# A third set of probabilities and a new order of all steps in a two-layer attention kernel

**Trace summary.** How to read it: one execution, slowest core, us unless ns; L and a number is a source line. 1 busy time by engine, 2 the same in 40 slices (tenths; PEclk the granted TensorE clock), 3 DMA queues, 4 the chain that set the end, 5 groups by cost and what they waited for, 6 DMA issues and landing times.

```text
span 382.4 us, 6437 instructions; the slowest of 8 cores (366.0 to 382.4 us)
## 1 busy us (share of the span) xinstructions
PE 351.4 (92%) x2280; PEld 157.6 (41%) x2280; DVE 295.5 (77%) x513; ACT 234.3 (61%) x358; POOL 145.0 (38%) x137
## 2 busy tenths in 40 slices
PE   4699996999999999999999999899899669988986
PEld 1325342223323333323355334354455336665562
DVE  7153679898998698999898889878966556899833
ACT  1322216557667788888896977579896615675532
POOL 3351337109000142235244461455355324764520
PEclk9655559899999999999999999999999969998989
DMA  6108804922000002000230041003600320000011
GB/s 156 28 21 125 103 1 68 123 22 81 4 1 2 0 4 84 0 23 21 51 90 1 4 114 27 2 1 81 140 3 3 74 51 3 0 2 2 1 55 56
DMA packets 16320, 15.55 MB, mean 41 GB/s; under 512 B 6640, under 2 KB 12704, under 8 KB 16288
## 3 DMA queue, kind: packets, MB, share of 16 engines
q1 hardware_dynamic: 15568, 15.14, 19.8%
q10 hardware_dynamic: 720, 0.00, 0.1%
HBM read 1.76 MB, written 1.05 MB: 7 GB/s over the span
## 4 chain that ended last, share of the span: by engine, by line
PE 75%; DVE 12%; issue 3%; SPq 2%; DMA 2%; ACT 2%; ACTq 2%; POOL 1%; POOLq 0%; DVEq 0%
PE o_ps L1111 14%; PE st L1095 12%; PE mxs L1072 10%; DVE mx_half L1371 6%; PE misc L975 5%; DVE dw L1400 3%; PE mxs L1064 3%; PE st L975 3%; SPq L768 2%; PE misc L943 2%; PE st L882 2%; PE st L1064 2%; PE misc L1072 2%; PE misc L937 2%; PE st L887 1%
## 5 line engine op out<-in xcount | busy, mean ns | idle before, releaser
L866 POOL TENSOR_TENSOR dw<-dw,dw_product 128x448 f32<-128x448 f32 (+3 forms) x93 | 106.0, 1149 | 162.5 <-ACT dw_product L1243 126.6
L1196 ACT ACTIVATE probs<-st 128x1024 f32<-128x1024 f32 x128 | 127.0, 1023 | 50.7 <-PE st L1095 40.3
L1371 DVE TENSOR_REDUCE mx_half<-mxs 128x1 f32<-128x512 f32 x200 | 131.0, 682 | 31.0 <-PE st L1064 18.4
L1400 DVE SCALAR_TENSOR_TENSOR dw<-padded,w_dw_sb,dw 128x448 f32<-128x448 f32 (+3 forms) x107 | 78.8, 772 | 6.3 <-POOL dw L866 5.7
L1095 PE MATMUL st<-q_stack,k_stack 99*128 99x512 bf16 (+1 forms) x320 | 75.2, 338 | 3.5 <-ACT probs L1196 1.8
L1072 PE MATMUL mxs<-k_stack,q_stack 96*128 96x512 bf16 x186 | 66.5, 387 | 2.8 <-DVE mx_half L1371 2.3
L1111 PE MATMUL o_ps<-probs,v_sb 128*32 128x512 f32 (+1 forms) x640 | 68.7, 522 | 0.0
L1243 ACT ACTIVATE dw_product<-padded,w_dw_sb 128x448 f32<-128x448 f32 (+3 forms) x93 | 58.7, 657 | 5.3 <-POOL dw L866 5.3
L1095 PEld LDWEIGHTS st<-q_stack,k_stack 99*128 99x128 bf16 x320 | 28.9, 98 | 38.0 <-issue 12.1
L1072 PEld LDWEIGHTS mxs<-k_stack,q_stack 96*128 96x128 bf16 x186 | 17.6, 98 | 55.2 <-DVE mx_half L1371 39.6
L1371 DVE TENSOR_REDUCE mx_half<-misc 128x1 f32<-128x512 f32 x33 | 22.5, 682 | 2.2 <-PE misc L1072 2.2
(11 more groups left out here) (223 smaller groups left out, 394.1 us busy)
## 6 DMA issues: line engine op xcount, KB each, us to landing
q_stack<-dw SPq DMA_DIRECT2D x48, 64.0 KB, 2.6
k_stack<-dw SPq DMA_DIRECT2D x24, 128.0 KB, 5.4
k_stack<-padded SPq DMA_DIRECT2D x32, 81.0 KB, 2.1
k_stack<-padded SPq DMA_DIRECT2D x16, 126.0 KB, 2.3
k_stack<-padded SPq DMA_DIRECT2D x16, 72.0 KB, 2.1
x_all<-in_x SPq DMA_DIRECT2D x4, 256.0 KB, 6.5
out<-x_all SPq DMA_DIRECT2D x4, 256.0 KB, 2.0
q_stack<-mx_part SPq DMA_DIRECT2D x18, 4.0 KB
```

Source lines behind the costliest of these rows:

```text
L866: pool.tensor_tensor(acc, acc, dw_product[:, adds % PRODUCTS, 0:n], ALU.add).then_inc(pool_adds, 1)
L1196: act.activation(probs[:, s % 2, heads, :], st[:, heads, :], ACT.Exp, scale=SCALE).then_inc(probs_ready, 1)
L1371: dve.tensor_reduce(mx_half[:, g % 2, at, kh:kh + 1], banks[COUNT.bank[step]], AX.X, ALU.max).then_inc(mx_taken, 1)
L1400: ins = dve.scalar_tensor_tensor(out=acc, in0=taps_of(b, c, t, tap), scalar=w, in1=acc, op0=ALU.mult, op1=ALU.add)
```

**Timings so far.**

- time, median of 2 runs: 382.88 us (382.1 to 383.67)
- profiled execution: 384.15 us, span of its slowest core 382.4 us
- spans of cores 0 to 7: 376.2, 366.0, 378.7, 380.2, 382.4, 373.7, 373.8, 371.3 us
- busy on core 4, TensorE (PE): 351.4 us (92%)
- VectorE (DVE): 295.5 us (77%)
- ScalarE (ACT): 234.3 us (61%)
- GpSimd (POOL): 145.0 us (38%)
- exponentials on ScalarE: 128 x 1023 ns, 127.0 us
- weighings on TensorE: 640 matmuls, 68.7 us
- scores on TensorE: 320 matmuls, 75.2 us

**Task.**

```python
# layer 1: x is (16, 128, 32, 32); s = 1024 positions, 8 heads of 16
qkv = xs @ W_proj + b_proj
q, k, v = jnp.split(qkv.reshape(b, s, HEADS, 48), 3, axis=-1)
w = jax.nn.softmax(jnp.einsum('bshd,bthd->bsth', q, k) * SCALE, axis=2)
res = jnp.einsum('bsth,bthd->bshd', w, v).reshape(b, s, 128)
out = res @ W_out + b_out + xs
# layer 2: qkv of 384 channels, and a 5x5 depthwise and grouped 1x1 convolution of it
qkv = _conv(x, w_qkv)
agg = _conv(_conv(qkv, w_dw, groups=384, pad=2), w_pw, groups=48)
qkv = jnp.concatenate([qkv, agg], axis=1)
# relu on q and k, v padded with a row of ones, heads of 8 channels
vk = jnp.einsum('bhdn,bhen->bhde', v, k)
out = jnp.einsum('bhde,bhen->bhdn', vk, q)
out = out[:, :, :-1] / (out[:, :, -1:] + EPS)
return x + _conv(out.reshape(B, -1, H, W), w_proj)
```

**Change tried.**

- A slot's probabilities now go to one of three sets. The third lies in two buffers that the second layer uses only later: l_raw of image 1 and q_agg. An exponential now waits for the weighing of three slots ago, not of two slots ago.
- The steps that fill those two buffers (aq, and rnum of image 1) wait until all weighings are done.
- In the front the wide projections (qf, kf) come ahead of k and q, and the first maxima come earlier.
- The order of all steps is new; in places the weighings of two slots stand close together. Which taps go to VectorE and which to GpSimd changes for some.

The diff, cut to its core:

```diff
@@ -170,154 +170,156 @@
 
 SCHEDULE = """
 # Front.
-k.0.0 kf.0.0 load_x.0 load_x.1 fills.0 qf.0.0 v.0.1 mx*5 q.0.0 mx*3 load_rest mx k.0.1 mx*2 kf.0.1 v.0.0 mx*4 v.1.1
-mx*2 load_stack.0.1.0 mx*5 load_stack.0.1.k w_qkv.0.0 q.0.1 mx*4 k.1.0 load_stack.0.0.0 mx*3 w_proj.0.0 mx*4 v.1.0 mx
-mxT.0.0 load_stack.0.0.k mx k.1.1 mx_rows.0 mx*2 load_stack.1.1.k beff.0.0 mx*3 fills.1 mx q.1.0
+qf.0.0 fills.0 load_x.0 kf.0.0 k.0.0 mx*2 load_x.1 mx load_rest mx q.0.0 mx*2 load_stack.0.1.0 mx*2 k.0.1 mx*4 kf.0.1
+load_stack.0.1.k v.0.0 load_stack.0.0.k mx*5 v.0.1 mx*4 q.0.1 load_stack.0.0.0 mx*3 w_qkv.0.0 w_proj.0.0 mx*2 v.1.1
+mx*2 k.1.0 mx*2 mx_rows.0 mx*5 mxT.0.0 mx*2 k.1.1 beff.0.0 mx*2 v.1.0 fills.1 q.1.0 mx*3
 # Slot 0.
-scores mx q.1.1 mx scores
+scores q.1.1 scores mx*2 load_stack.1.0.k
 # Slot 1.
-scores load_stack.1.0.k mx*3 scores mx weigh pw_full mx
+scores mx*3 pw_full scores weigh padding load_stack.1.1.k mx
 # Slot 2.
-scores load_stack.0.0.1 load_conv_w mx*2 scores weigh mx conv_w
+scores mx load_stack.0.0.1 scores mx*2 weigh mx_rows.1 mx*2 load_conv_w
...
 # Behind all attention.
-dve.1.0.0 osum.1.5 dve.1.1.0 o_wide.8 den.1.5 dve.1.0.0 clear o_copy.9 dve.1.0.2 dve.1.0.0 conv.1.8 load_conv.3
-pool.1.1.0 o_wide.9 dve.1.1.0 wout.1.2 pool.1.1.0 anm.0.1 dve.1.1.0 lift.1.0 dve.1.0.0 lift.1.3 dve.1.1.0 pool.1.1.0*2
-dve.1.1.0 pool.1.1.1 dve.1.0.0*2 lift.1.7 lift.1.1 pool.1.0.0 lift.1.5 lift.1.6 pool.1.1.0 dve.0.1.0 qkv.1.2 dve.1.1.0
...
+dve.0.0.2 osum.1.5 dve.1.1.0 den.1.4 den.1.5 dve.1.1.0 o_copy.9 dve.1.0.2 wout.1.2 pool.1.1.0 dve.1.1.0 o_wide.9
+dve.1.1.0 pool.1.0.2 anm.0.0 pool.1.0.0 qkv.1.2 pool.1.0.0 pool.1.1.0 dve.1.0.0 pool.1.1.0*2 anm.0.3 anm.0.1 lift.1.2
+lift.1.5 dve.1.2.0 pool.1.1.0 dve.0.1.0 pool.1.0.0 lift.1.6 dve.1.0.0 conv.1.8 load_conv.3 pool.1.2.0 dve.1.1.0
...
@@ -686,15 +688,22 @@
             image = conv_stack(BUILT, i % STACK_ROWS)[:, i // STACK_ROWS, :].rearrange("p (y x) -> p y x", x=PW)
             return image[:, :, PAD:PAD + SIDE]
 
+        def probs_of(s, i):
+
+            if s % 3 < 2:
+                return probs[:, s % 3, SETS[i][0]:SETS[i][-1] + 1, :]
+            return (l_raw[:, 1, :] if i == 0 else q_act[1][:, :]).rearrange("p (h n) -> p h n", n=HALF)
+
         def pairs(s, i):
 
             g, j = SLOT_LIST[s]
+            weights = probs_of(s, i)
             if width(g) == HALF:
-                return [(j, h, st[:, h, :], probs[:, s % 2, h, :]) for h in SETS[i]]
+                return [(j, h, st[:, h, :], weights[:, h - SETS[i][0], :]) for h in SETS[i]]
             kt, said = 2 * j + i, []
             for h in range(QUAD):
                 bank, columns = SETS[i][h // 2], slice(h % 2 * 256, h % 2 * 256 + 256)
-                said.append((kt, h, st[:, bank, columns], probs[:, s % 2, bank, columns]))
+                said.append((kt, h, st[:, bank, columns], weights[:, h // 2, columns]))
             return said
 
         def weighed(s):
@@ -1145,6 +1154,7 @@
                     act.wait_ge(stack_cleared, 1)
                     ins = act.copy(lifted(i), grid(src[:, 0:rows_in(b, PIECES[b] - 1) * SIDE]))
                 if name == "aq":
+                    act.wait_ge(pv_done, ALL_SLOTS)
                     ins = act.activation(q_act[1][:, half(i)], src, ACT.Relu)
                 if name in ("rnm", "anm"):
                     act.wait_ge(pads_ready, 1)
@@ -1159,6 +1169,8 @@
                         ins = act.copy(w[:, n].rearrange("p (h d) -> p h d", d=DH + 1)[:, :, 0:DH],
                                        src[:, tile(n)].rearrange("p (h d) -> p h d", d=DH))
                 if name == "rnum":
+                    if b:
+                        act.wait_ge(pv_done, ALL_SLOTS)
                     ins = act.copy(l_raw[:, b, half(i)], src)
                 if name == "anum":
                     if b:
@@ -1191,9 +1203,9 @@
 
                     _, s, i = step
                     heads = slice(SETS[i][0], SETS[i][-1] + 1)
-                    need(act, pv_done, s - 1)
+                    need(act, pv_done, s - 2)
                     act.wait_ge(st_full, len(SETS) * s + i + 1)
-                    act.activation(probs[:, s % 2, heads, :], st[:, heads, :], ACT.Exp, scale=SCALE).then_inc(
+                    act.activation(probs_of(s, i), st[:, heads, :], ACT.Exp, scale=SCALE).then_inc(
                         probs_ready, 1)
                 elif kind == "o_copy":
```

More of the change, by code:

```diff
@@ L176 @@
+mx*2 k.1.0 mx*2 mx_rows.0 mx*5 mxT.0.0 mx*2 k.1.1 beff.0.0 mx*2 v.1.0 fills.1 q.1.0 mx*3
 # Slot 0.
-scores mx q.1.1 mx scores
+scores q.1.1 scores mx*2 load_stack.1.0.k
 # Slot 1.
-scores load_stack.1.0.k mx*3 scores mx weigh pw_full mx
+scores mx*3 pw_full scores weigh padding load_stack.1.1.k mx
 # Slot 2.
-scores load_stack.0.0.1 load_conv_w mx*2 scores weigh mx conv_w
+scores mx load_stack.0.0.1 scores mx*2 weigh mx_rows.1 mx*2 load_conv_w
 # Slot 3.
-scores mx_rows.1 mx w_pw.0.0 scores mx*2 weigh mx
+scores*2 w_pw.0.0 mx weigh mx
@@ L184 @@
 # Slot 4.
-scores mx scores mx*3
+scores mx*2 scores mx*2
 # Slot 5.
-scores mx weigh mx scores mx*3 weigh load_stack.0.1.1
+scores mx weigh mx*3 scores mx
 # Slot 6.
-scores mx mxT.0.1 weigh mx scores load_stack.1.0.0 mx
+scores conv_w mx weigh mxT.0.1 weigh scores mx*2
 # Slot 7.
-scores mx*2 scores mx*2 weigh mx*2
+scores mx*2 scores mx weigh mx*3
 # Slot 8.
-scores mx scores mx o_copy.0 weigh mx
+scores*2 mx o_copy.0 weigh load_stack.0.1.1 mx
 # Slot 9.
-scores*2 osum.0.0 mx*2 weigh mx*2 den.0.0 weigh o_wide.0 mx
+scores mx*2 o_wide.0 scores load_stack.1.0.0 mx*2
@@ L196 @@
 # Slot 10.
+scores osum.0.0 mx weigh mx*2 den.0.0 weigh mx*2 scores mx
+# Slot 11.
 scores mx*2 scores mx*2
-# Slot 11.
-scores mx scores mx*2 weigh mx*2
 # Slot 12.
-scores*2 mx*3 weigh
+scores weigh mx*2 scores mx*2
 # Slot 13.
-scores mx*2 scores mx*2 weigh mx mxT.0.2
+scores mx mx_rows.2 weigh mx scores mx*2 weigh mx
 # Slot 14.
-scores mx scores mx
+scores mxT.0.2 scores mx
 # Slot 15.
-scores mx*2 weigh scores mx*2 padding weigh mx*2
+scores mx*3 scores mx weigh mx*3
 # Slot 16.
-scores mx scores mx o_copy.1 mx weigh mx
+scores*2 mx weigh mx*3 weigh mx o_copy.1
@@ L210 @@
 # Slot 17.
-scores mx mx_rows.2 scores mx osum.0.1 o_wide.1 mx
+scores o_wide.1 mx osum.0.1 scores mx*2 weigh den.0.1 mx
 # Slot 18.
-scores mx weigh*2 mx den.0.1 scores mx*2 wout.0.0 mx*2
+scores mx weigh mx*2 wout.0.0 scores mx*2
 # Slot 19.
-scores qkv.0.0 pool.0.0.0 mx weigh scores mx pool.0.0.0 qkv.0.2 mx
+scores qkv.0.0 mx*2 pool.0.0.0 scores weigh mx qkv.0.2 dve.0.0.0
 # Slot 20.
-scores mx scores mx pool.0.0.0 rnm.0.0 mx*2 weigh mx*2 dve.0.0.0
+scores mx*2 pool.0.0.0 rnm.0.0 scores mx*2
@@ L218 @@
 # Slot 21.
-scores qkv.0.4 pool.0.0.0 scores mx pool.0.0.0*2 mx weigh mxT.0.3 mx*2 mx_rows.3 weigh
+scores weigh mx*2 pool.0.0.0 qkv.0.4 scores mx
 # Slot 22.
-scores mx scores mx dve.0.0.0 mx
+scores mxT.0.3 weigh mx*2 weigh mx_rows.3 dve.0.0.0 mx pool.0.0.0 scores mx rnm.0.1 mx
 # Slot 23.
-scores rnm.0.1 scores mx*2 pool.0.0.0 weigh mx*3
+scores*2 mx*3 weigh pool.0.0.0
 # Slot 24.
-scores*2 weigh mx pool.0.0.0 o_copy.2 mx
+scores mx*3 scores dve.0.0.0 weigh mx o_copy.2 mx*2
 # Slot 25.
-scores*2 mx load_stack.1.0.1 mx*2 weigh mx
+scores weigh scores mx*2
@@ L228 @@
 # Slot 26.
-scores o_wide.2 mx scores osum.0.2 mx*2 weigh mx
+scores osum.0.2 mx scores o_wide.2 mx pool.0.0.0 mx weigh mx
 # Slot 27.
-scores mx pool.0.0.0 den.0.2 mx scores load_stack.1.1.0 mx pool.0.0.1 mx
+scores mx load_stack.1.0.1 load_stack.1.1.0 pool.0.0.0 den.0.2 mx scores
 # Slot 28.
-scores dve.0.0.0 mx weigh mx*2 scores dve.0.0.0 pool.0.0.0 mx weigh
+scores mx pool.0.0.1 mx dve.0.0.0 weigh mx scores mx*2 weigh mx pool.0.0.0 mx_rows.4
 # Slot 29.
-scores mx*2 pool.0.0.0 scores mx weigh mx
+scores pool.0.0.0 mx scores mx weigh mx*2
@@ L236 @@
 # Slot 30.
-scores mx scores mxT.1.0 weigh mx_rows.4 mx
+scores mxT.1.0 scores mx*2 weigh pool.0.0.0*2
 # Slot 31.
-scores mx*3 weigh mx pool.0.0.0*2 scores mx*3
+scores mx*2 pool.0.0.1 pool.0.0.0 mx weigh mx scores mx
 # Slot 32.
-scores mx o_copy.3 weigh mx*2 pool.0.0.1 scores osum.0.3 mx*2 pool.0.0.1 o_wide.3
+scores mx*2 o_copy.3 mx weigh pool.0.0.0 mx*2 scores mx*2 dve.0.0.1
 # Slot 33.
-scores mx pool.0.0.1 mx dve.0.0.0 weigh scores mx pool.0.0.1 mx den.0.3
+scores osum.0.3 o_wide.3 scores pool.0.0.1 mx*2 weigh mx den.0.3 mx dve.0.0.0 dve.0.0.1 weigh pool.0.0.1
@@ L244 @@
 # Slot 34.
-scores mx scores pool.0.0.1 mx weigh dve.0.0.0 mx wout.0.1
+scores pool.0.0.1 pool.0.0.0 mx*2 wout.0.1 scores mx*2
 # Slot 35.
-scores mx*2 scores dve.0.0.1 qkv.0.1 pool.0.0.0 mx*2 weigh mx qkv.0.3 mx pool.0.1.0
+scores qkv.0.1 mx pool.0.0.1 load_stack.1.1.1 mx weigh mx*2 pool.0.1.0 dve.0.0.0 qkv.0.3 mx dve.0.0.0 scores mx
+qkv.0.5
 # Slot 36.
-scores mx*2 scores dve.0.1.0 load_stack.1.1.1 mx dve.0.0.0 qkv.0.5 pool.0.0.0 weigh rnm.0.2 pool.0.1.0 mx
+scores mx dve.0.1.0 weigh scores mx rnm.0.2 mx dve.0.0.0
@@ L250 @@
 # Slot 37.
-scores mx scores pool.0.0.0 mx*2 weigh
```

(74 more changed lines are left out.)

**Forecast.** It took TensorE, 92% busy, to bound most of the span, so only its idle and clock could be won: 382.9 - 2.5 - 4 - 1.8 - 0.5 = 374.1 us, predicted as 374 us, range 364 to 384 us.

**Effect.** Run time went down by 7.1%.

The changed kernel is faster: the ratio to the kernel before is 0.9289, with a 95% interval of 0.9217 to 0.9361. On a kernel before of 383.33 us (median of 10 runs) this is 356.1 us (0.9289 x 383.33), 27 us less. Its own median of 11 runs is 364.83 us, since in seven of them one or two cores stood at 361.9 to 363.5 us with a mean clock of 0.934 to 0.939; the ratio leaves those runs out, and the other four took 354.47 to 357.35 us. The profiled execution took 355.52 us, with spans of 353.4, 348.2, 349.3, 347.0, 353.8, 351.9, 347.9 and 344.4 us on cores 0 to 7.

The account below looks back on a forecast made before the run.

Parts of the forecast that it names:

- The step on the clock: Front: with TensorE's idle cut from 3.6 to 1.1 us, some cores should keep the full clock; counted 4 us.
- the earlier start: Front, core 4: with the wide pair first, the first maxima should start at about 11 us; 2.5 us won.
- The step on the tail: Tail: the same work in another order, counted as zero.
- The step on the slots: Attention slots: third set saves TensorE's 1.8 us wait for probabilities; fewer changes between weighings and scores give 0.5 us.
- fewer changes between kinds of matmul: Attention slots: fewer changes between weighings and scores give a few tenths of a microsecond, entered as 0.5 us.

**Why the prediction was wrong.**

**The outcome and its main cause.** The forecast was 374 us, in a range of 364 to 384 us. The direction was right. The time came to about 356 us (ratio 0.9289, 0.9217 to 0.9361), below the range. Of the 26.2 us by which the median core became shorter, 13.6 us lie in the front, and their main cause is the clock of TensorE there. Before, ScalarE's first eviction waited for the bias of the plain key projection, TensorE stood idle for 2.1 to 3.6 us on seven of eight cores, and on those seven the clock fell to half (1.2 of 2.4 GHz) by 14 us, on the slowest until after 56 us. In the changed kernel the idle is 0 to 1.1 us and seven of eight cores hold the full clock from 12 to 24 us. Projecting the wide pair first and changing nothing else cut the time by 3.4% (13 us); leaving the order alone and filling the idle with 14 useless matmuls cut it by 2.8% (10.8 us). The second shows that the idle acts through the clock: TensorE's first maxima still began late there, at 14.24 us against 11.28 us in the changed kernel on core 4, and it had 3.19 us more work. The forecast sum had 6.5 us for the front, 2.3 us for the slots and nothing for the tail; the medians gave 13.6, 5.3 and 7.3 us.

**The step on the clock: right mechanism, size wrong.** It took the idle to cost the clock, compared core 4 with core 1, and then counted 4 us, a quarter of the 16.4 us between them, because 1.1 us of idle would stay and the slowest core sets the time. With the 2.5 us for the earlier start that made 6.5 us for the front. That was the term too small by the most: the runs gave 13 us for the wide pair first. The idle that stayed was mostly less than forecast: on core 4 of the changed kernel it was zero, and only two of eight cores had the forecast 1.0 to 1.1 us. The bias transfers had been issued by 5.8 us there, and by 8.1 us on core 4 in the profile of before, so that ScalarE's first eviction ran at 7.98 us, between the projections. The median front became 13.6 us shorter. Two readings of the trace of before already pointed to the larger number: core 1, with no idle, started its scores at 48.1 us and core 4 at 62.0 us. And the clock of core 4 was down until 56.9 us, not about 50 us.

The caution behind the quarter was not empty, though, and here luck has a part. Core 0 of the changed kernel lost its clock with 1.01 us of idle and core 6 kept it with 1.11 us. With the new front alone, the one core that lost it (after 1.23 us of idle) took 377.3 us at a mean clock of 0.923, where the other seven took 360.6 to 364.9 us. In seven of the eleven timed runs of the changed kernel one or two cores took 361.9 to 363.5 us at a mean clock of 0.934 to 0.939, where the others took 344.7 to 355.0 us. That looks like the same loss, but these runs left no trace, so it is not shown; if it is, the 27 us are what the change brings when no core loses the clock for long, and the 18.5 us between the two medians (383.33 and 364.83 us) are what it brings more often.

**The step on the tail: failed.** The prediction called the tail the same work in another order and put it at zero. It did not look into it, and the tail became 7.3 us shorter, from 80.4 to 73.1 us in the median of the cores. It kept that with the old front put back (72.8 us) and with two sets of probabilities (71.9 us), and did not have it with the new front alone (81.3 us) or the third set alone (81.7 us); so it comes from the order of slots and tail. The windows of core 3, whose clock was 0.98 or more through the new tail, show where (busy us and instructions of PE, PEld, DVE, ACT and POOL, then the granted clock). Before, with the first window and the sum of all:

```profile
300.50:310.50 10.00, 5.37 (x50) 2.56 (x54) 6.50 (x12) 4.57 (x10) 6.11 (x5) 0.73 0.42 100
...
sum 80.50, PE 67.59 PEld 43.43 DVE 56.16 ACT 37.86 POOL 36.13; mean PE 13.52 PEld 8.69 DVE 11.23 ACT 7.57 POOL 7.23
```

The changed kernel:

```profile
276.70:286.70 10.00, 7.85 (x80) 5.60 (x77) 7.81 (x15) 5.89 (x14) 5.95 (x5) 1.00 0.44 105
...
sum 71.30, PE 61.41 PEld 40.39 DVE 49.74 ACT 38.94 POOL 38.37; mean PE 12.28 PEld 8.08 DVE 9.95 ACT 7.79 POOL 7.67
```

VectorE has 6.4 us less to do in the tail (56.2 and 49.7 us) and GpSimd 2.2 us more: it was not the same work. The schedule has 54 taps of VectorE behind all attention before and 45 in the changed kernel, and 32 and 37 of GpSimd, which could have been counted beforehand. TensorE idles 4.6 us of the first 10 us before, at a granted clock of 0.73, and 2.2 us after, at 1.00. The clock is one part of it: in the median, TensorE stood at half clock for 13.7 us of the old tail and 5.4 us of the new one. Core 3 of the kernel with the idle filled has the old tail and core 0 of the changed kernel the new one, and both stood at half clock for 6.8 us of it:

```profile
287.50:364.90 77.40, 65.13 (x511) 41.89 (x508) 56.59 (x99) 38.41 (x88) 36.10 (x36) 0.96 0.10 28
```

```profile
280.70:353.40 72.70, 64.82 (x511) 42.45 (x508) 49.03 (x90) 39.16 (x90) 38.88 (x39) 0.95 0.11 31
```

TensorE's busy time is nearly the same, VectorE has 7.6 us less to do, and the tail is 4.7 us shorter. By this one pair of cores some 5 of the 7.3 us come with the moved work and the rest with the clock. No run moved the taps alone.

The new tail was not at its best on the slowest core. On cores 4 and 5 of the changed kernel the clock stood at a third level, 0.81, for much of the time from 313 us on, and their tails took 76.5 and 75.9 us, where the other six took 70.6 to 73.4 us. The rest of the tail of core 4:

```profile
313.30:353.80 40.50, 36.74 (x184) 23.51 (x182) 20.23 (x40) 15.70 (x35) 12.77 (x14) 0.76 0.07 27
```

**The step on the slots: sum too small, reason half right.** The prediction gave the third set 1.8 us, what TensorE had waited for probabilities, and 0.5 us for fewer changes between kinds of matmul. The slots gained 5.3 us. The third set alone gained nothing (238.3 us with and without it), although it took away the exponentials' wait for weighings: on an engine that is not the bottleneck that wait cost nothing. Nor did it take away the 1.8 us: TensorE still waited that long for probabilities, so the missing set was not what it had waited for. The new order alone, with two sets, lost 2.5 us (240.8 us). Together they gave 233.0 us. The mistake was to price two parts of a change one by one when one makes room for the other, and to hold that only TensorE's idle and clock could be won: with the third set in both, the new order made its busy time 2.5 us shorter on core 4 at full clock (230.8 and 228.3 us). Of this 1.6 us lie in the maxima (72.6 and 71.0 us, one maximum fewer); what in the order brings it stays open. A part of the 5.3 us comes from the front too: on five cores of the kernel before, 3.3 to 3.4 us of half clock fell into the slots, and on none of the changed kernel. The three cores of before without it took 237.6 to 238.0 us, about 5 us more than the 233.0 us of the changed kernel.

**The two levels of the clock in the front.** The granted clock in the fronts of these traces is at one of two levels, half and full, and the shortest 16-row maxima take 1056 ns at the lower and 587 ns at the higher. A row between, such as 0.57, is a window with a change in it. The Trainium skill, "TensorE: Matmul & The Clock Gate", section "What's actually happening", says that "the default state is throttled, and activity releases the throttle". The traces agree with that start: from start to start the first projections take 1.7 to 1.8 us, as at half clock, and the third takes 1.02 us where the clock has risen by then, as on core 5 of the kernel before.

**What to carry to other kernels.**

Read the clock beside the busy share, core by core: a front that is fully busy at half clock is half wasted, and a core that escaped by chance shows what the others can win. Look for the first pause of TensorE behind its first work, and for the one small transfer or the order of evictions that opens it; useless matmuls in the pause are a quick test of what it costs. And do not price a buffer and a new order apart, nor call a stage unchanged before its work is counted.

**What the runs showed of the hardware.**

- **How long the clock stayed down.** On core 4 of the kernel before it fell at 12.5 us and came back at 56.9 us, although TensorE was busy, by the profile, for 12.0 of 12 us from 24 to 36 us and again from 36 to 48 us. On core 0 of the changed kernel it was back by 24 us.
- **Idle and clock over 64 cores** (eight cores in each of eight profiled executions; idle between the third projection and the next matmul, clock from 12 to 24 us). With 0 to 0.97 us all 35 cores kept the full clock. With 1.01 to 1.68 us 5 of 10 kept it, in no order of length: 1.68 us was survived, 1.01 us was not. With 1.83 to 4.05 us none of 19 kept it. These are the lengths that occurred behind these projections, and no run varied the length alone.
- **The clock column early in a run.** It says 1.00 from 0 to 12 us on cores whose projections run at half speed (1.7 to 1.8 us from start to start, where a later one takes 1.06 us). The first level on record stands at 7.7 to 12.0 us, and the column counts what lies ahead of it as full; there the durations are the better witness.
- **A third level of the clock.** It stood at 0.81 late in the tails of cores 4 and 5 of the changed kernel (from 313.5 and 313.3 us on) and of cores of four other kernels, the earliest at 313 us; in no front and no slot.
